# A graph network's edges in chunks of 128 instead of 125, and lane numbers of its sorts in bf16

## What was changed

The edge lists are first copied to DRAM tensors of 25,088 entries whose last 88 entries are node `NPAD - 1`, a padding row. All that runs over edges then has 196 chunks of 128. The slots of a layer go from 148 to 147, `OPEN` from 52 to 51, the groups of `edge_rows` from 50 to 49. The comparisons of the sorts read their lane numbers from a bf16 table centred on zero, with the keys' parts shifted alike.

```diff
-EC = 125
-NC = E // EC
-assert NC * EC == E
+EC = 128
+NC = 196
+EP = NC * EC
+assert EP - EC < E <= EP and NC % 4 == 0
...
-NT = 592
+NT = NC + NB * SUB
 SLOTS = NT // 4
 RB = 56
...
-OPEN = 52
+OPEN = NC // SUB + 2
...
+                nc.vector.tensor_scalar(k["centred"][:, :], k["count"][:, :], float(-NCOL // 2), None, ALU.add)
...
-    eng.dma_start(k["PRE"][E:E + P, :], k["zero"][:, 0:HID]).then_inc(k["zeroed"], 16)
+    eng.dma_start(k["PRE"][EP:EP + P, :], k["zero"][:, 0:HID]).then_inc(k["zeroed"], 16)
...
-                        nc.gpsimd.iota(rec[:, :, 1], pattern=[[EC, NC]], base=0, channel_multiplier=1)
+                        nc.gpsimd.iota(part[:, 2, :], pattern=[[EC, NC]], base=0, channel_multiplier=1)\
+                          .then_inc(conv, 1)
...
+                    else:
+                        dve.wait_ge(conv, 1)
+                        nc.vector.tensor_scalar(rec[:, :, 1], part[:, 2, :], float(E - 1), None, ALU.min)
                     nc.vector.tensor_copy(rec[:, :, 0], keycol[:, :])
...
+                    nc.vector.tensor_scalar(hic[:, :], hi[:, :], float(-NCOL // 2), None, ALU.add)
+                    ch.link(nc.vector.tensor_scalar(lo[:, :], lo[:, :], float(-NCOL // 2), None, ALU.add))
...
                     def onehots(c, u, q):
 
                         wait(dve, counted, c - 1)
-                        nc.vector.tensor_scalar(ohlo[:, u, :], k["count"][0:EC, 0:P], lo[:, bass.ds(c, 1)],
+                        nc.vector.tensor_scalar(ohlo[:, u, :], k["centred"][0:EC, 0:P], lo[:, bass.ds(c, 1)],
                                                 None, ALU.is_equal)
-                        nc.vector.tensor_scalar(ohhi[:, u, :], k["count"][0:EC, :], hi[:, bass.ds(c, 1)],
+                        nc.vector.tensor_scalar(ohhi[:, u, :], k["centred"][0:EC, :], hic[:, bass.ds(c, 1)],
                                                 None, ALU.is_equal).then_inc(oh, 1)
                     steps(dve, [(0, onehots)], NC, 2, 2, 2)
...
-                    pool.dma_start(SRT[E + 1:E + 2, :], minus[0:1, :]).then_inc(edge, 16)
+                    pool.dma_start(SRT[EP + 1:EP + 2, :], minus[0:1, :]).then_inc(edge, 16)
...
-                steps(dve, [(0, equal), (0, weigh), (1, messages), (2, finish)], NC, RE, RE, RE)
+                steps(dve, [(0, equal), (0, weigh), (1, messages), (2, finish)], NC, RE, RE, NC % RE)
...
-                steps(act, [(0, score), (2, keep)], NC, RE, RE, RE)
+                steps(act, [(0, score), (2, keep)], NC, RE, RE, NC % RE)
...
-                steps(sp, [(0, store)], NG, 2, 2, 2)
+                steps(sp, [(0, store)], NG, 2, 2, 1)
                 for u in range(2):
-                    sp.wait_ge(sto[u], 16 * (NG // 2))
+                    sp.wait_ge(sto[u], 16 * len(range(u, NG, 2)))
...
+EW = 100
...
+        ends = ph.sb("ends", [EW, 2, E // EW], I32)
+        more = ph.sb("more", [1, EP - E], I32)
+        filled, copied = ph.sem("filled"), ph.sem("copied")
...
+        loads += [(ends[:, x, :], a[name].rearrange("(p m) -> p m", p=EW)) for x, name in enumerate(("src", "dst"))]
...
+                sp.wait_ge(filled, 1)
+                for x, name in enumerate(("src", "dst")):
+                    sp.dma_start(k[name][0:E].rearrange("(p m) -> p m", p=EW), ends[:, x, :]).then_inc(copied, 16)
+                    sp.dma_start(k[name][E:EP].rearrange("(a m) -> a m", a=1), more[:, :]).then_inc(copied, 16)
+                sp.wait_ge(copied, 64)
...
+                nc.vector.memset(more[:, :], NPAD - 1).then_inc(filled, 1)
...
-            "AGG": dram("AGG", (NPAD, D)), "PRE": dram("PRE", (E + P, HID)),
+            "AGG": dram("AGG", (NPAD, D)), "PRE": dram("PRE", (EP + P, HID)),
+            "src": dram("SRC", (EP,), I32), "dst": dram("DST", (EP,), I32),
...
+            k["centred"] = early.enter_context(nc.sbuf_tensor("centred", [P, NCOL], BF16))
...
-            sort("by_src", a["src"], None, deg, keyrow, by_src)
+            sort("by_src", k["src"], None, deg, keyrow, by_src)
...
-            sort("by_dst", a["dst"], a["src"], deg, keyrow, by_dst)
+            sort("by_dst", k["dst"], k["src"], deg, keyrow, by_dst)
```

More of the change, by code:

```diff
@@ L202, in sort_edges @@
         lo = ph.sb("lo", [EC, NC])
-        hi = ph.sb("hi", [EC, NC])
+        hi, hic = ph.sb("hi", [EC, NC]), ph.sb("hic", [EC, NC])
         part = ph.sb("part", [EC, 3, NC], I32)
@@ L217, in sort_edges @@
             cols_ps = h.ps("cols_ps", [P, 512])
-            loaded, conv, turned, cols, oh, counted, chain, offed = (
-                h.sem(x) for x in ("loaded", "conv", "turned", "cols", "oh", "counted", "chain", "offed"))
+            loaded, conv, rows_in, turned, cols, oh, counted, chain, offed = (
+                h.sem(x) for x in ("loaded", "conv", "rows_in", "turned", "cols", "oh", "counted", "chain", "offed"))
             nload = 2 if other is not None else 1
@@ L226, in _ @@
                         sp.dma_start(raw[:, 1, :, :], rows(other)).then_inc(loaded, 16)
-                    sp.dma_start(keyrow[:, 1:1 + E],
-                                 key.rearrange("(a e) -> a e", a=1).broadcast_to([P, E])).then_inc(loaded, 16)
+                    sp.dma_start(keyrow[:, 1:1 + EP],
+                                 key.rearrange("(a e) -> a e", a=1).broadcast_to([P, EP])).then_inc(loaded, 16)
                     sp.wait_ge(loaded, 16 * (nload + 1))
@@ L239, in _ @@
                     if other is None:
-                        nc.gpsimd.iota(rec[:, :, 1], pattern=[[EC, NC]], base=0, channel_multiplier=1)
+                        nc.gpsimd.iota(part[:, 2, :], pattern=[[EC, NC]], base=0, channel_multiplier=1)\
+                          .then_inc(conv, 1)
                 @block.vector
                 def _(dve):
-                    ch = Chain(dve, chain, 8)
+                    ch = Chain(dve, chain, 9)
                     ch.start(0)
@@ L249, in _ @@
                         last = nc.vector.tensor_copy(rawf[:, x, :, :], raw[:, x, :, :])
-                    last.then_inc(conv, 1)
+                    last.then_inc(rows_in, 1)
                     dve.wait_ge(turned, 1)
@@ L287, in _ @@
                 def _(pe):
-                    pe.wait_ge(conv, 1)
+                    pe.wait_ge(rows_in, 1)
                     for x in range(nload):
@@ L300, in _ @@
                     steps(pe, [(0, count)], NC, 2, 2, 2)
-                    pe.wait_ge(chain, 5)
+                    pe.wait_ge(chain, 6)
                     nc.tensor.matmul(cols_ps[:, 0:NCOL], k["one"][:, 0:P], deg[:, :], start=True, stop=True)
@@ L426, in _ @@
                     sp.dma_start(srt[:, x, :, :, :],
-                                 SRT[shift:shift + E, :].rearrange("(a c p) w -> c a p w", a=2, p=EC))\
+                                 SRT[shift:shift + EP, :].rearrange("(a c p) w -> c a p w", a=2, p=EC))\
                       .then_inc(loaded, 16)
@@ L432, in _ @@
                 if other is None:
-                    sp.dma_start(keyrow[:, 1:1 + E],
-                                 keys_dram.rearrange("(a e) -> a e", a=1).broadcast_to([P, E]))\
+                    sp.dma_start(keyrow[:, 1:1 + EP],
+                                 keys_dram.rearrange("(a e) -> a e", a=1).broadcast_to([P, EP]))\
                       .then_inc(rowed, 16)
@@ L882, in total @@
                     ins.then_inc(summed, 1)
-                steps(pe, [(1, total)], NC, RE, RE, RE)
+                steps(pe, [(1, total)], NC, RE, RE, NC % RE)
 GC = 4
@@ L951, in scan @@
                     nc.vector.tensor_tensor(mean[:, u, :], total[:, u, :], inv[:, :], ALU.mult).then_inc(summed, 1)
-                steps(dve, [(0, scan)], NG, 2, 2, 2)
+                steps(dve, [(0, scan)], NG, 2, 2, 1)
             @block.scalar
@@ L965, in keep @@
                         nc.scalar.activation(rows[u][:, m, :], psP[m][0:EC, :], ACT.Copy).then_inc(kept, 1)
-                steps(act, [(0, turn), (1, keep)], NG, 2, 4, 2)
+                steps(act, [(0, turn), (1, keep)], NG, 2, 4, 1)
             @block.tensor
@@ L985, in project @@
                         last.then_inc(projected, 1)
-                steps(pe, [(0, turn), (1, project)], NG, 2, 4, 2)
+                steps(pe, [(0, turn), (1, project)], NG, 2, 4, 1)
 def source_rows(nc, k, deg):
@@ L996, in _ @@
             def _(pool):
-                nc.gpsimd.iota(none[:, :], pattern=[[0, NCOL]], base=E, channel_multiplier=1,
+                nc.gpsimd.iota(none[:, :], pattern=[[0, NCOL]], base=EP, channel_multiplier=1,
                                allow_small_or_imprecise_dtypes=True).then_inc(made, 1)
@@ L1760, in _ @@
                 steps(sp, [(0, load)], NB, RL, HEAD, TAIL)
-                sp.dma_start(keyrow[:, 1:1 + E],
-                             keys.rearrange("(a e) -> a e", a=1).broadcast_to([P, E])).then_inc(rowed, 16)
+                sp.dma_start(keyrow[:, 1:1 + EP],
```

(10 more changed lines are left out.)

## The computation

```python
def sage_conv(h, Wl, b, Wr):
    agg = segment_sum(h[src], dst, N) * inv_deg
    return agg @ Wl.T + b + h @ Wr.T
def _gcn_layer(x, W, b, src, dst, norm, n):
    h = x @ W
    return segment_sum(h[src] * norm[:, None], dst, n) + b
# third block
agg_sum, agg_max = segment_sum(edge_attr, src, N), segment_max(edge_attr, src, N)
h = concatenate([x, agg_sum, agg_max, agg_sum / maximum(cnt, 1), u[batch]], 1)
h = relu(h @ W1 + b1) @ W2 + b2 + x
# fourth block
score = exp(clip(einsum('ehd,ehd->eh', K[src], Q[dst]) / sqrt(DH), -5, 5))
h_attn = segment_sum(V[src] * score, dst) / (segment_sum(score, dst) + 1e-6)
# then h_attn @ Wo, layer norm, feed-forward, layer norm
```

## The kernel as it stood

| | |
|---|---|
| time before, median of 3 runs | 8671.41 us (8670.75 to 8673.67) |
| profiled execution, its own time | 8679.78 us |
| its span | 8678.1 us |
| PE busy | 6115.5 us (70%) |
| DVE busy | 5702.4 us (66%) |
| POOL busy | 4334.8 us (50%) |
| ACT busy | 3113.7 us (36%) |
| mean granted TensorE clock | 0.859 |

### Its profile

How to read it: one execution, slowest core, us unless ns; L and a number is a source line. 1 busy time by engine, 2 the same in 40 slices (tenths; PEclk the granted TensorE clock), 3 DMA queues, 4 the chain that set the end, 5 groups by cost and what they waited for, 6 DMA issues and landing times. The chain is left out here.

```text
span 8678.1 us, 154967 instructions
## 1 busy us (share of the span) xinstructions
PE 6115.5 (70%) x31268; PEld 4257.9 (49%) x31268; DVE 5702.4 (66%) x18840; ACT 3113.7 (36%) x8019; POOL 4334.8 (50%) x3897
## 2 busy tenths in 40 slices
PE   5759966487979866667766743499998932222998
PEld 1324412175867645545646533388887621112554
DVE  6967769587778776756567777544444334444898
ACT  0422204252523236635614324422322410000887
POOL 0754407746554442234354543245553047777899
PEclk9989959799999988889999965699999965555999
DMA  4023320086756466657655565566665952222554
GB/s 192 2 98 120 120 82 1 4 273 195 233 161 214 158 199 230 213 161 234 192 157 190 162 188 181 166 186 191 189 191 183 347 173 50 50 51 54 162 166 138
DMA packets 854330, 1357.49 MB, mean 156 GB/s; under 512 B 209272, under 2 KB 324070, under 8 KB 852958
## 3 DMA queue, kind: packets, MB, share of 16 engines
q1 hardware_dynamic: 487116, 929.10, 32.4%
q0 software_dynamic: 213888, 244.08, 11.6%
q10 hardware_dynamic: 152978, 180.04, 5.8%
HBM read 697.22 MB, written 655.64 MB: 156 GB/s over the span
## 5 line engine op out<-in xcount | busy, mean ns | idle before, releaser
L1281 POOL DMA_INDIRECT gcn_G<-T,by_dstother x600 | 762.9, 1271 | 1066.1 <-PE gcn_psS L1366 671.8
L1281 POOL DMA_INDIRECT sage_G<-T,by_dstother x600 | 760.2, 1267 | 915.4 <-PE sage_psS L1366 648.5
L1366 PE MATMUL gcn_psS<-gcn_G,gcn_OH 125*128 x3552 | 609.8, 325 | 437.7 <-DVE gcn_OH L1416 315.2
L1433 DVE SCALAR_TENSOR_TENSOR sage_AG<-sage_psS,WS_inv,sage_AG 128x128 f32 x1776 | 621.8, 350 | 366.2 <-DVE sage_AG L1433 170.1
L1433 DVE SCALAR_TENSOR_TENSOR gcn_AG<-gcn_psS,WS_dinv,gcn_AG 128x128 f32 x1776 | 622.5, 350 | 340.2 <-DVE gcn_AG L1433 171.8
L1366 PEld LDWEIGHTS gcn_psS<-gcn_G,gcn_OH 125*128 125x128 f32 x3552 | 524.5, 226 | 546.8 <-issue 545.2
L877 PE MATMUL e_psS<-e_msg,e_same 125*125 125x136 f32 x400 | 158.6, 500 | 739.7 <-issue 550.9
L1720 ACT ACTIVATE mlp_HT<-mlp_psH,m_b 128x512 f32<-128x512 f32 x392 | 269.5, 688 | 772.6 <-PE mlp_psH L1669 772.6
L1366 PEld LDWEIGHTS sage_psS<-sage_G,sage_OH 125*128 125x128 f32 x3552 | 466.7, 199 | 125.6 <-issue 108.5
L1366 PE MATMUL sage_psS<-sage_G,sage_OH 125*128 x3552 | 506.5, 287 | 20.0 <-POOLq L1274 12.4
L1644 POOL DMA_INDIRECT mlp_R<-PRE,ridx x392 | 422.7, 1078 | 192.5 <-issue 109.5
(11 more groups left out here) (365 smaller groups left out, 16639.1 us busy)
## 6 DMA issues: line engine op xcount, KB each, us to landing
sage_AG<-S SPq DMA_DIRECT2D x294, 256.0 KB
T<-sage_To SPq DMA_DIRECT2D x294, 256.0 KB
S<-sage_So SPq DMA_DIRECT2D x294, 256.0 KB
gcn_AG<-S SPq DMA_DIRECT2D x294, 256.0 KB
T<-gcn_To SPq DMA_DIRECT2D x196, 256.0 KB
S<-gcn_So SPq DMA_DIRECT2D x196, 256.0 KB
KV<-qkv_out ACTq DMA_DIRECT2D x98, 512.0 KB, 4.5
PRE<-pre_rows SPq DMA_DIRECT2D x50, 1000.0 KB
```

Source lines behind the costliest of these rows:

```text
L1281: pool.indirect_dma_start(out=G[:, c % RG * D:(c % RG + 1) * D], out_offset=None, in_=T_in[:, :], in_offset=bass.IndirectOffsetOnAxis(ap=b ...
L1366: last = nc.tensor.matmul(psS[s][:, m * P:(m + 1) * P], OH[:, s, m * P:(m + 1) * P], G[:, bass.ds(at[m], D)], start=True, stop=True)
L1433: nc.vector.scalar_tensor_tensor(here, psS[s][:, m * P:(m + 1) * P], WS[:, bass.ds(it.lin(SUB, m), 1)], here, ALU.mult, ALU.add)\
```

## On the chip

The kernel now needs 3.4% less time.

The change took the kernel from 8672.54 us to 8376.34 us (medians of 4 runs each): a ratio of 0.9655, 95% interval 0.9638 to 0.9672, or 296 us less. The profiled execution took 8378.48 us.

The account below looks back on a forecast made before the run. The prediction took the VectorE and TensorE pair loop to bound the histograms and GpSimd's scatter issue the ranking by source; elsewhere it mostly kept paces and cut chunks, groups and turns. Terms summed to minus 109 us: 8562 us, range 8510 to 8612.

Parts of the forecast that it names:

- The failed step: Attention: its 4.87 us a chunk was kept and four chunks of 200 taken off, minus 19 us.
- The ranking by source: Sort ranking by source: GpSimd issues one scatter a chunk, 1.50 us; only four chunks fewer count, minus 6 us.
- By destination: Sort ranking by destination, 1.59 us a chunk: GpSimd must wait for VectorE at times, so minus 16 us.
- The histograms: Pair loops of both sorts: bf16 lane numbers cut some 130 ns, 0.668 to 0.56 us a chunk, minus 48 us.
- The forecast's own loop: Histogram pair loop: comparisons of 286 and 418 ns, a 507 ns matmul and two handovers, shared by two buffers.
- The convolutions: Six convolution layers: one opening turn and one slot fewer in each, minus 15 us.
- The opening turn: Convolution layers: of 3.9 us a slot, one opening turn fewer should give 2.5 us.
- Edge rows: Edge-row stage: one group of 50 fewer at 10.7 us, minus 10 us.
- The SAGE gathers' matmuls: Matmuls: rows of 128 in place of 125 partitions cost them nothing.
- The rival: Convolutions: one in twelve more gather matmuls takes 577 ns, not 275; six layers lose 180 us, 8742 us; slower had 0.04.
- The copy of the edge lists: Ahead of the first sort: two stores and a wait in series, plus 5 us.

## Looking back

### Why the forecast had the sign right and missed the size

The time lay outside the range: 8562 us was forecast, 8510 to 8612, and 8376 was measured, 296 us less than before where 109 had been summed.

**The failed step: an indirect DMA of 128 rows was priced like one of 125.** The sum took each stage's pace a chunk from the kernel before and took off four chunks of 200; attention was to give 19 us. It gave 159 (969.6 to 810.3 us). GpSimd issues three indirect DMAs a chunk there and they set its pace, and the sum had no term for what a different number of rows does to one; with 128 rows they took 0.98, 0.94 and 1.02 us where those of 125 rows took 1.23, 1.22 and 1.23, and the pace fell from 4.87 to 4.15 us. That this is the main cause is shown by a kernel that kept 200 chunks of 125 and only padded these three DMAs to 128 rows: 143 us less than before (ratio 0.9835), 4.12 us a chunk. The four chunks fewer, at 4.15 us each, are the other 17 us of the 159.

The shape of the cost was measured in one run with six row counts: 2554 ns at 127 rows, 1210 at 125, 992 at 120, 976 at 128, 940 at 112 and 910 at 64. All lie within 30 ns of one line in the rows divided by their largest divisor up to 16, 13.4 ns for each. The Trainium skill, "DMA: Bandwidth & Descriptors", section "Why a DMA increments its semaphore by 16 and not by 1", says that a transfer is split over the largest number of DMA engines up to 16 that divides the outer dimension of both its sides. By that rule 128 rows go over 16 engines and 125 over 5, and the trace agrees in that 120 rows (15 engines) cost nearly what 128 do and 127 (one engine) by far the most. No view here shows which engines took part, so the split itself rests on the page; what the traces also show is that the transfer is cut up differently. In the run with six row counts the three DMAs of a chunk made about 112 packets at 128, 120 and 112 rows, some 290 at 125 and 1060 at 127, and over the whole program the queue of GpSimd's DMAs went from 213,888 packets before to 109,888 after, for 1% fewer bytes.

The trace of the kernel before had the warning. One indirect DMA there already moved 128 rows, the MLP's gather, here in its tile view, with the SAGE layers' gather of 125 rows behind it:

```profile
L1644 POOL DMA_INDIRECT mlp_R<-PRE,ridx x392: 945/959/1508, 5579.3 to 6643.4; - x196
```

```profile
L1281 POOL DMA_INDIRECT sage_G<-T,by_dstother x600: 1196/1206/1727, 2007.8 to 3669.6; - x150
```

Its rows are four times as wide (2 KB against 512 bytes), and it still takes 959 ns where the narrow one takes 1206. A dearer-looking transfer that is cheaper is a difference to explain before pricing a change of shape.

**The ranking by source: -24.5 us for a forecast of -6.** It was said to run at GpSimd's floor of 1.50 us a chunk, which no faster VectorE shortens. That floor itself fell, the scatter from 1190 to 957 ns, and then VectorE set the pace: GpSimd waited for it before 186 of 196 scatters, before the change only once. With the lane numbers put back in f32 the stage took 287.1 us and its scatter 1084 ns, with bf16 274.2 us and 957 ns. So -12.9 us is bf16 and -11.6 the chunk size, and the scatter's own fall goes with both. By destination -18.9 was measured for -16, and that closeness is partly luck: the stage took 316.2 us in the profile of the kernel before but 307 in both kernels with the DMAs of another stage padded, which leave it as it was, so some 9 us may be chance. The steadier part is the 13.4 us of bf16.

**The histograms: the mechanism right, the sum wrong, -31.4 us for -48.** The forecast took 130 ns off two comparisons in a loop shared by two buffers. bf16 did halve the part that grows with the lanes: (316 - 254) / 264 lanes is 0.23 ns a lane, where f32 had 0.50. But the pair loop came to 0.602 us a chunk, not 0.56: of 134 ns taken off the two comparisons only 67 reached the pace (0.669 us with f32 lanes and 128 partitions). The forecast's own loop says so: half of (286 + 418 + 507 ns and the handovers) is the 0.668 us of before when the handovers are 125 ns, and with 130 ns less it gives 0.603. The 0.56 was a slip of the sum; without it the two histograms would have been forecast at some -30 us, and the whole at -91. The Trainium skill, "VectorE: DVE Perf Modes", section "What auto-detection actually checks", gives a one-source operation in SBUF its fastest mode only if all its tensors are 16-bit; the trace agrees, 418 to 316 ns for 392 lanes.

**The convolutions: -56.5 us for -15.** Here executions of one and the same stage can differ by 16 us (the three SAGE layers, unchanged, took 1728.3 us in one kernel and 1744.7 in another), so the parts are rough, and added up they come to more than 56.5. The opening turn was priced at 2.5 us a layer, and from first gather to first transpose the five layers that have transposes lost 3.3 us on average, which is close; the shorter gathers alone took only 0.5 to 1.3 us off it, by which of the two kernels with the old gathers they are compared. The shorter gathers, not in the sum, are worth 22 us: that is what padding them alone gave in the kernel before (13 to 30). The largest difference left is in the third SAGE layer: its part behind the opening took 600.2 us before and 575.8 after. Stretches of it, before and then after (us, then busy us and count of PE, PEld, DVE, ACT and POOL, granted clock, DMA share, GB/s):

```profile
3134.00:3734.00 600.00, 377.53 (x2052) 312.66 (x2053) 421.12 (x1521) 402.11 (x1243) 135.81 (x108) 0.80 0.66 223
```

```profile
3044.00:3618.00 574.00, 359.84 (x2057) 295.53 (x2056) 417.84 (x1514) 402.21 (x1243) 110.85 (x108) 0.85 0.68 233
```

Nearly the same work passes in 574 us instead of 600, TensorE busy 360 us instead of 378, at a granted clock of 0.85 instead of 0.80. With 200 chunks this part took 600.2, 609.9 (attention alone padded) and 607.5 us (the gathers alone widened), with 196 chunks 575.8 and, with f32 lanes, 582.6. The unchanged stage itself differed by 10 us, so the 24 to 34 us go with the number of chunks and turns and not with the gathers, and whether bf16 has a part in them these single executions cannot show. Whether the shorter stage raised the clock or the clock shortened the stage stays open; one opening turn cannot be given back alone, since the length of the opening hangs on the slots, and it was not tried.

**What came as said.** Edge rows lost 10.5 us for one group of 50 (forecast 10). The SAGE gathers' matmuls took no longer with 128 partitions than with 125 (275 ns median in both). The rival, that the shifted turns of the convolutions meet the lower clock more often, did not come: the granted clock over the whole program was 0.868 after 0.859, and in the third SAGE layer it rose.

**The copy of the edge lists, forecast at +5 us.** No run shows its price by itself. The first histogram's first matmul started at 70.0 us instead of 68.2, and all that lies outside the sorts, edge rows, layers and attention moved by -0.2 us together.

In sum, padding alone accounts for 143 + 22 us, bf16 for 62 to 69, and what is left by subtraction, about 65 us, goes with the smaller number of chunks, groups and turns, with the third SAGE layer's difference in it, and with the shorter indirect DMAs of the rankings, which no run tells apart from it.

### What to carry to other kernels

Where a stage's pace is set by GpSimd issuing indirect DMAs, look at the number of rows in one: pad it to a count that splits 16 ways before touching anything else, since three useless rows in 128 bought 143 us here. A prime count such as 127 is a trap (its DMA took 2.6 times the 976 ns of 128). And when a change alters a transfer's shape, find a row of that shape in the same trace and price by it.

### What the runs showed of the hardware that was not expected

An indirect DMA of 127 rows held GpSimd for 2554 ns and one of 128 for 976, and one of half the rows, 64, for 910. An estimate from the line through these durations is that about 860 ns do not depend on the rows at all. The shorter issue comes with a faster landing too: 2.3 us instead of 3.1 for attention's scatter, and 6.7 us at 127 rows.
